# Ten lookup fields, eight blocks: four fields of block 0 split, one-hots made three fields ahead, the last block in another order

## The chip, the cores and the metric

The kernel runs on one core of one Trainium2 chip. The time is that of one execution on the device, in microseconds (us); the kernel before was timed in three runs. Five engines work side by side, each in its own order: TensorE (PE, with its weight loads as PEld), VectorE (DVE), ScalarE (ACT), GpSimd (POOL) and SyncE (SP, which here only issues DMAs). They wait for each other by semaphores.

## The reference

A recommendation tower. For each of 2048 samples 26 embedding rows of 128 numbers are looked up, all pairs of the 27 features (dense features first) are multiplied, and three dense layers follow:

```python
e = stack([tbl_f[ids[:, f]] for f in range(26)], axis=1)       # 2048 x 26 x 128
combined = concatenate([dense[:, None, :], e], axis=1)           # 27 features
inter = einsum('bfd,bgd->bfg', combined, combined)
z = concatenate([dense, inter[:, iu, ju]], axis=1)               # pairs f < g: 351
h = concatenate([z, dense], axis=1)                              # 607
h = maximum(h @ W_top1 + b_top1, 0)                              # 512
h = maximum(h @ W_top2 + b_top2, 0)                              # 256
y = h @ W_top3                                                   # 1
```

All is float32. Ten tables have 1000 rows, the others 1250 to 125000.

## The kernel before, in words

The 2048 samples are worked in eight blocks of 256 (i = 0 to 7; LAST is 7). A block's embeddings are collected in `emb`, 27 features for each sample, and the layers of block i - 1 are worked inside block i.

The ten small tables stay in SBUF and are read by TensorE: a lookup of field k multiplies the table, in 8 chunks of 125 rows, with a one-hot matrix that VectorE makes by comparing ids with row numbers (`make_onehot`, L728). A field's one-hots are two parts of four chunks; the buffer `onehot` has PARTS = 4 of them, so two fields. In block 0 each chunk is one product of plain float32 with `tbl_raw` (L359). Later blocks use the table split into a high and a low part of type float32r and two products for each chunk (L363). ScalarE makes the high part (`make_high`, L570), VectorE the low part (`make_low`, L712); the low part lies where the raw table lay, so it waits until the raw table has been used. Two fields fill a PSUM bank, and ScalarE copies it to `emb` (`place_onehot`, L580).

The other 16 fields are gathered from HBM by POOL, four indirect DMAs for each of 8 groups in a block (L333), up to RING = 6 groups ahead. TensorE transposes a group (`transposes`, L372), ScalarE places it (`place_rows`, L597). In blocks 0 to 6 a group is two fields, in the last block four fields of half the samples.

When all features of a block are placed, TensorE makes the interactions (`grams`, L389, 8 banks), ScalarE copies each bank to `inter` (`copy_grams`, L607), SP stores them to a scratch in HBM in 12 DMAs and reads them back in another order as `x`. VectorE splits x into high and low (`split_x`, L744 and L746); `layer1` on TensorE takes three products for each chunk (L401), ScalarE applies bias and relu (`relu1`, L615), VectorE splits h1 (`split_h1`, L754 and L756), `layer2` follows, then `relu2` (L622) and in the next block `layer3` (L431), whose result VectorE copies (`copy_y`, L762).

TensorE's order in blocks 1 to 6 is: lookups 0, 1, transposes 0, layer 3 of block i - 2, transposes 1, lookups 2, 3, transposes 2, lookups 4, 5, transposes 3, lookups 6, 7, transposes 4, layer 1 of block i - 1, transposes 5, lookups 8, 9, transposes 6, layer 2, transposes 7, grams. The other engines' orders are written out by hand in the same way.

The last block's own layers are worked in two halves of 128 samples (`last_layer1` L453, `last_layer2` L467, `last_layer3` L477) in plain float32, with weights that SP loads again into the space of `emb` (`w1_last`, `w2_last`). SP's order there is: wait for the copies of the first half of the grams, 12 stores, three weight loads, three loads of x; then the second half's stores, of which ScalarE and POOL issue two thirds. `last_layer1(0)` waits for all of these first loads and for `w_last_ready`, a sum of two weight parts that VectorE makes (L815).

Of the kernel before, what the change touches and what calls it, by code (L numbers as in the profile page):

```python
# [14 lines left out]
BLOCK = 2 * HALF  # L15
BLOCKS = BATCH // BLOCK
LAST = BLOCKS - 1
# [7 lines left out]
def build_tower(nc, dense_e, dense_x, gather_ids, onehot_ids, tables, small_tables, row_numbers,  # L25
# [12 lines left out]
    PARTS = 4  # L38
# [25 lines left out]
    with ctx:  # L64
# [34 lines left out]
        h1r = [sb(f"h1_{p}", [128, K1, BLOCK], f32r) for p in ("hi", "lo")]  # L99
# [243 lines left out]
        def _(pe):  # L343
            def lookup(i, k):
                u = k // 2
                if i == 0:
                    pe.wait_ge(raw_loaded[k], 32)
                if i == 1:
                    pe.wait_ge(low_made[k], 1)
                if k % 2 == 0:  # L350
                    wait(pe, onehot_placed, UNITS * i + u - 1)
                b = (UNITS * i + u) % 2
                o = ps_o[b][:, BLOCK * (k % 2):BLOCK * (k % 2 + 1)]
                for q in range(2):
                    part = 2 * (NO * i + k) + q
                    pe.wait_ge(onehot_ready, part + 1)
                    for c in range(PCH):
                        if i == 0:
                            mm = pe.matmul(o, tbl_raw[:, k, PCH * q + c, :],  # L359
                                           onehot[:, part % PARTS, c, :].bitcast(f32),  # L360
                                           start=(q + c == 0), stop=(q == 1 and c == PCH - 1))
                        for p in range(2 if i else 0):
                            mm = pe.matmul(o, tbl[p][:, k, PCH * q + c, :], onehot[:, part % PARTS, c, :],  # L363
                                           start=(q + c + p == 0), stop=(q == 1 and c == PCH - 1 and p == 1))
                    mm.then_inc(onehot_used, 1)
# [137 lines left out]
            for i in range(1, LAST):  # L503
                lookup(i, 0)
                lookup(i, 1)
                transposes(i, 0)
                if i > 1:
                    layer3(i - 2)
                transposes(i, 1)
                lookup(i, 2)  # L510
                lookup(i, 3)
                transposes(i, 2)
                lookup(i, 4)
                lookup(i, 5)
                transposes(i, 3)
                lookup(i, 6)
                lookup(i, 7)
                transposes(i, 4)
                layer1(i - 1, range(K1))
                transposes(i, 5)  # L520
                lookup(i, 8)
                lookup(i, 9)
                transposes(i, 6)
                layer2(i - 1)
                transposes(i, 7)
                grams(i, range(BANKS))
# [13 lines left out]
            for k in range(6, NO):  # L540
                lookup(i, k)
            grams(i, range(BANKS // 2))
            transposes(i, 4)
            layer1(i - 1, range(K1))
            transposes(i, 5)
            transposes(i, 6)
            layer2(i - 1)
# [15 lines left out]
        def _(act):  # L563
# [76 lines left out]
            make_high(3)  # L640
            place_rows(0, 2)
            make_high(4)
            place_onehot(0, 1)
            make_high(5)
            place_rows(0, 3)
            place_onehot(0, 2)
            place_rows(0, 4)
            make_high(6)
            place_rows(0, 5)
            make_high(7)  # L650
            place_onehot(0, 3)
            make_high(8)
            make_high(9)
# [7 lines left out]
            for i in range(1, LAST):  # L661
# [13 lines left out]
                place_rows(i, 6)  # L675
                relu2(i - 1)
                place_rows(i, 7)
# [10 lines left out]
            place_onehot(i, 3)  # L688
            place_onehot(i, 4)
            copy_grams(i, range(BANKS // 2))  # L690
            place_rows(i, 4)
            relu1(i - 1, 0)
            place_rows(i, 5)
            relu1(i - 1, 1)
            place_rows(i, 6)
            place_rows(i, 7)
            relu2(i - 1)
# [8 lines left out]
        def _(dve):  # L706
            def make_low(n):
                high, low, raw = homes_of(n)
                if n < NO:
                    dve.wait_ge(onehot_used, 2 * (n + 1))  # L710
                dve.wait_ge(high_made[n], 1)
                nc.vector.tensor_tensor(low, raw, high.bitcast(f32), ALU.subtract  # L712
                                        ).then_inc(low_made[n], 1)
# [25 lines left out]
            def split_x(m):  # L739
                wait(dve, l1_done, K1 * m)  # L740
# [9 lines left out]
            def split_h1(m):  # L750
                wait(dve, l2_done, K2 * m)
# [30 lines left out]
            for k in range(2, NO):  # L782
                make_onehot(0, k)
                if k < 8:
                    make_low(k - 2)
            make_onehot(1, 0)
            make_low(6)
            add_dense_weights()
            make_low(7)
            make_low(8)  # L790
            make_onehot(1, 1)
            make_low(9)
            for n in (DENSE_ITEM, NO, W2_ITEM):
                make_low(n)
            for i in range(1, BLOCKS):
                make_onehot(i, 2)
# [5 lines left out]
                if i == LAST:  # L802
                    make_onehot(i, 8)
                    make_onehot(i, 9)
                split_x(i - 1)
                if i < LAST:
                    make_onehot(i, 8)
                    make_onehot(i, 9)
                split_h1(i - 1)
                if i < LAST:  # L810
                    make_onehot(i + 1, 0)
                    make_onehot(i + 1, 1)
            copy_y(LAST - 1)
# [3 lines left out]
                                    ).then_inc(w_last_ready, 1)  # L817
            last_relus(0)
# [72 lines left out]
```

## Time and profile before

| | us |
|---|---|
| median of three runs | 380.23 |
| lowest and highest | 379.78 and 381.23 |
| the profiled execution, its time | 382.37 |
| the profiled execution, its span | 380.5 |

The profile is of one execution. Its span is counted from the first to the last recorded instruction, and times in the rows below are microseconds from the start of the span. The mean granted clock of TensorE was 0.991 of full speed. The views that matter are the busy table, the chain of waits (the work that ended last, followed back from the end), the timelines of single engines, and the busy time, granted clock and DMA share of chosen stretches.

### The profile page before, as it was taken

The numbers are of one execution on the slowest core, as the hardware profiler recorded it, in microseconds if no ns is written. First come the engines' busy times: TensorE is split into PE (matmuls) and PEld (weight loads), VectorE is DVE, ScalarE is ACT, GpSimd is POOL, SyncE is SP. The second block draws the span as 40 slices with busy tenths as digits, with TensorE's granted clock in tenths as the row PEclk, the third lists the DMA queues.
The fourth block names the chain that finished last, engine by engine and source line by source line (L and its number), as shares of the span: only waits on it lengthen the run. The fifth ranks groups of instructions, "written<-read, shape, count | busy, mean of one in ns | idle before, by whom it ended". The sixth has DMA issues, their size and how long they took to land.

```text
span 380.5 us, 10237 instructions
## 1 busy us (share of the span) xinstructions
PE 348.3 (92%) x4249; PEld 330.2 (87%) x4249; DVE 257.3 (68%) x796; ACT 142.0 (37%) x227; POOL 252.6 (66%) x265
## 2 busy tenths in 40 slices
PE   1788989899899989999899989999899989999787
PEld 1677879799899989999899989999898989988776
DVE  4679694999359972899169952999089934981122
ACT  2243447333543334334533444333532254224311
POOL 5787777777777777777777777777777777500030
PEclk9999999899999999999999999999999999999899
DMA  7999633643256133633255224443264324403520
GB/s 190 249 265 256 147 84 75 131 126 97 56 105 164 51 100 71 152 101 98 57 121 147 81 74 92 116 118 99 58 139 128 97 57 94 120 12 41 151 58 1
DMA packets 45091, 41.65 MB, mean 109 GB/s; under 512 B 31595, under 2 KB 37021, under 8 KB 45046
## 3 DMA queue, kind: packets, MB, share of 16 engines
q1 hardware_dynamic: 35872, 23.93, 26.3%
q0 software_dynamic: 8368, 16.94, 17.2%
q8 instruction: 33, 0.54, 0.6%
q10 hardware_dynamic: 806, 0.14, 0.2%
q14 instruction: 12, 0.10, 0.1%
HBM read 35.33 MB, written 5.65 MB: 108 GB/s over the span
## 4 chain that ended last, share of the span: by engine, by line
PE 65%; DVE 18%; POOL 6%; ACT 4%; issue 4%; DMA 3%; ACTq 0%
PE ps_o L363 23%; PE ps_m L401 16%; PE ps_g L389 14%; DVE onehot L728 13%; POOL rows L333 6%; PE ps_t L372 4%; PE ps_o L359 3%; DMA rows<-tables,idx 2%; DVE x_lo L746 2%; ACT emb L597 2%; PE ps_m L431 2%; ACT h L622 1%; DVE x_hi L744 1%; PE ps_o L453 1%; DVE w_lo L712 1%
## 5 line engine op out<-in xcount | busy, mean ns | idle before, releaser
L333 POOL DMA_INDIRECT rows<-tables,idx x256 | 249.3, 974 | 81.0 <-issue 76.8
L728 DVE TENSOR_SCALAR onehot<-oh_ids,rownum 125x256 fp32r<-125x256 int16 x640 | 198.1, 383 | 69.9 <-PE ps_o L363 58.2
L363 PE MATMUL ps_o<-onehot,tbl_hi 125*128 125x256 f32 x560 | 144.8, 296 | 2.6 <-DVE onehot L728 1.8
L363 PE MATMUL ps_o<-onehot,tbl_lo 125*128 125x256 f32 x560 | 138.3, 284 | 0.0
L363 PEld LDWEIGHTS ps_o<-onehot,tbl_hi 125*128 125x128 f32 x560 | 107.7, 192 | 8.8 <-DVE onehot L728 4.7
L363 PEld LDWEIGHTS ps_o<-onehot,tbl_lo 125*128 125x128 f32 x560 | 108.0, 193 | 0.0
L580 ACT ACTIVATE emb<-ps_o 128x512 f32<-128x512 f32 x40 | 32.7, 818 | 123.9 <-PE ps_o L363 113.3
L389 PEld LDWEIGHTS ps_g<-emb 128*54 128x54 f32 x2048 | 53.4, 129 | 12.7 <-ACT emb L597 9.7
L389 PE MATMUL ps_g<-emb 128*54 128x54 f32 x2048 | 54.9, 214 | 10.3 <-ACT emb L597 9.2
L597 ACT ACTIVATE emb<-ps_t 128x512 f32<-128x512 f32 x64 | 50.4, 790 | 25.0 <-PE ps_t L372 24.9
L359 PE MATMUL ps_o<-onehot,tbl_raw 125*128 125x256 f32 x160 | 37.9, 394 | 7.9 <-DMA tbl_raw<-small_tables 7.9
L607 ACT ACTIVATE inter<-ps_g 128x432 f32<-128x432 f32 x64 | 34.0, 530 | 26.2 <-PE ps_g L389 24.1
L372 PE MATMUL ps_t<-ident,rows 128*128 128x128 f32 x256 | 38.6, 274 | 4.8 <-DMA rows<-tables,idx 4.8
L359 PEld LDWEIGHTS ps_o<-onehot,tbl_raw 125*128 125x128 f32 x160 | 31.1, 199 | 12.1 <-DMA tbl_raw<-small_tables 7.9
L372 PEld LDWEIGHTS ps_t<-ident,rows 128*128 128x128 f32 x256 | 29.7, 142 | 7.2 <-DMA rows<-tables,idx 4.5
L401 PE MATMUL ps_m<-x_hi,w_hi 128*128 128x256 f32 (+1 forms) x112 | 32.9, 294 | 0.4
L401 PE MATMUL ps_m<-x_lo,w_hi 128*128 128x256 f32 (+1 forms) x112 | 31.7, 283 | 0.0
L401 PE MATMUL ps_m<-x_hi,w_lo 128*128 128x256 f32 (+1 forms) x112 | 31.6, 282 | 0.0
L210 POOL DMA_DIRECT2D last_scratch<-inter x4 | 2.5, 659 | 32.6 <-ACT inter L607 32.6
L401 PEld LDWEIGHTS ps_m<-x_hi,w_hi 128*128 128x128 f32 (+1 forms) x112 | 21.4, 191 | 1.6 <-DVE x_lo L746 1.4
L615 ACT ACTIVATE h<-ps_m,b1s 128x256 f32<-128x256 f32 x28 | 11.7, 470 | 27.4 <-PE ps_m L401 27.4
L401 PEld LDWEIGHTS ps_m<-x_lo,w_hi 128*128 128x128 f32 (+1 forms) x112 | 21.4, 191 | 0.0
(58 smaller groups left out, 235.8 us busy)
## 6 DMA issues: line engine op xcount, KB each, us to landing
oh_ids<-onehot_ids SPq DMA_DIRECT2D x16, 320.0 KB, 3.8
tbl_raw<-small_tables SPq DMA_DIRECT2D x10, 448.0 KB
rows<-tables,idx POOLq DMA_INDIRECT x256
interaction_scratch<-inter SPq DMA_DIRECT2D x28, 91.0 KB
x<-interaction_scratch SPq DMA_DIRECT2D x21, 117.0 KB
interaction_scratch<-inter SPq DMA_DIRECT2D x28, 42.2 KB
interaction_scratch<-inter SPq DMA_DIRECT2D x28, 39.0 KB
dense<-dense_e SPq DMA_DIRECT2D x8, 128.0 KB, 3.3
```

What stands on the lines that cost most here:

```text
L333: pool.indirect_dma_start(rows[:, G % RING, k, :], None, tables[field], bass.IndirectOffsetOnAxis(ap=idx[:, 4 * G + k:4 * G + k + 1], axis=0),
L359: mm = pe.matmul(o, tbl_raw[:, k, PCH * q + c, :], onehot[:, part % PARTS, c, :].bitcast(f32), start=(q + c == 0), stop=(q == 1 and c == P ...
L363: mm = pe.matmul(o, tbl[p][:, k, PCH * q + c, :], onehot[:, part % PARTS, c, :], start=(q + c + p == 0), stop=(q == 1 and c == PCH - 1 and ...
L372: mm = pe.transpose(ps_t[G % 2][:, 128 * k:128 * (k + 1)], rows[:, G % RING, k, :], ident[:, :])
L389: mm = pe.matmul(ps_g[q % 2][GROUP_COLS * j:GROUP_COLS * j + TWIN_COLS, TWIN_COLS * u:TWIN_COLS * (u + 1)], pair, pair, start=True, stop=T ...
L401: mm = pe.matmul(o, w[a][0:r, c, 128 * n:128 * (n + 1)], v[b][0:r, c, :], start=(m == 0), stop=(m == len(terms) - 1))
L431: mm = pe.matmul(ps_m[1][:, t:t + 1], h2[:, c, 128 * t:128 * (t + 1)], w3s[:, c:c + 1], start=(c == 0), stop=(c == K2 - 1))
L580: nc.scalar.activation(emb_view[:, :, f:f + 2], ps_o[U % 2][:, :].rearrange("d (k e) -> d e k", k=2), ACT.Copy).then_inc(onehot_placed, 1)
L597: nc.scalar.activation(dst, src, ACT.Copy).then_inc(rows_placed, 1)
L607: nc.scalar.activation(inter[:, :, :, BANK_PAIRS * q:BANK_PAIRS * (q + 1)], src, ACT.Copy).then_inc(gram_copied, 1)
L615: nc.scalar.activation(h1[:, n, :], ps_m[bank][:, BLOCK * (n % 2):BLOCK * (n % 2 + 1)], ACT.Relu, bias=b1s[:, n:n + 1]).then_inc(h1_ready, 1)
L728: op = nc.vector.tensor_scalar(onehot[:, part % PARTS, c, :], ids, rownum[0:TPART, PCH * q + c:PCH * q + c + 1], None, ALU.is_equal)
```

## The change

- PARTS goes from 4 to 6, so the one-hot buffer holds three fields. The two halves of h1 get no buffers of their own any more: they lie in those of x (`h1r = xr`). `split_x(m)` now waits for layer 2 of the block before instead of layer 1, and `split_h1(m)` waits for all of layer 1 of its own block.
- In block 0 fields 0 to 5 stay in plain float32; fields 6 to 9 use the split tables, which ScalarE and VectorE make ahead of fields 3 to 5.
- VectorE makes the one-hots of fields 0, 1 and 2 of the next block at the end of a block.
- In blocks 1 to 6 transposes 7 stand ahead of layer 2, and ScalarE places group 7 ahead of `relu2`.
- In the last block layer 1 stands ahead of lookups 8 and 9, and the first half of the grams behind transposes 4; layer 2 follows transposes 5. VectorE splits x ahead of one-hots 8 and 9, as in other blocks, and sums the last weights ahead of `copy_y`.

The diff, its core:

```diff
-    PARTS = 4
+    PARTS = 6
+    NATIVE = range(6)
...
-        h1r = [sb(f"h1_{p}", [128, K1, BLOCK], f32r) for p in ("hi", "lo")]
+        h1r = xr
...
             def lookup(i, k):
                 u = k // 2
-                if i == 0:
+                native = i == 0 and k in NATIVE
+                if native:
                     pe.wait_ge(raw_loaded[k], 32)
-                if i == 1:
+                elif i < 2:
                     pe.wait_ge(low_made[k], 1)
...
-                        if i == 0:
+                        if native:
...
-                        for p in range(2 if i else 0):
+                        for p in range(0 if native else 2):
...
                 transposes(i, 6)
+                transposes(i, 7)
                 layer2(i - 1)
-                transposes(i, 7)
                 grams(i, range(BANKS))
...
             lookup(i, 5)
             transposes(i, 3)
-            for k in range(6, NO):
-                lookup(i, k)
+            lookup(i, 6)
+            lookup(i, 7)
+            layer1(i - 1, range(K1))
+            lookup(i, 8)
+            lookup(i, 9)
+            transposes(i, 4)
             grams(i, range(BANKS // 2))
-            transposes(i, 4)
-            layer1(i - 1, range(K1))
             transposes(i, 5)
+            layer2(i - 1)
             transposes(i, 6)
-            layer2(i - 1)
             transposes(i, 7)
             grams(i, range(BANKS // 2, BANKS))
...
             place_rows(0, 1)
-            make_high(3)
+            make_high(6)
             place_rows(0, 2)
-            make_high(4)
             place_onehot(0, 1)
-            make_high(5)
+            make_high(7)
+            make_high(8)
             place_rows(0, 3)
+            make_high(9)
             place_onehot(0, 2)
             place_rows(0, 4)
-            make_high(6)
+            make_high(3)
             place_rows(0, 5)
-            make_high(7)
             place_onehot(0, 3)
-            make_high(8)
-            make_high(9)
+            make_high(4)
+            make_high(5)
...
                 place_rows(i, 6)
+                place_rows(i, 7)
                 relu2(i - 1)
-                place_rows(i, 7)
                 copy_grams(i, range(BANKS))
...
             place_onehot(i, 3)
+            relu1(i - 1, 0)
+            relu1(i - 1, 1)
             place_onehot(i, 4)
+            place_rows(i, 4)
             copy_grams(i, range(BANKS // 2))
-            place_rows(i, 4)
-            relu1(i - 1, 0)
             place_rows(i, 5)
-            relu1(i - 1, 1)
+            relu2(i - 1)
             place_rows(i, 6)
             place_rows(i, 7)
-            relu2(i - 1)
...
-                if n < NO:
+                if n in NATIVE:
                     dve.wait_ge(onehot_used, 2 * (n + 1))
...
             def split_x(m):
-                wait(dve, l1_done, K1 * m)
+                wait(dve, l2_done, K2 * m)
...
             def split_h1(m):
-                wait(dve, l2_done, K2 * m)
+                dve.wait_ge(l1_done, K1 * (m + 1))
...
-            for k in range(2, NO):
+            make_onehot(0, 2)
+            make_onehot(0, 3)
+            make_low(0)
+            make_onehot(0, 4)
+            make_onehot(0, 5)
+            make_low(1)
+            make_low(2)
+            for k in range(6, NO):
+                make_low(k)
                 make_onehot(0, k)
-                if k < 8:
-                    make_low(k - 2)
+            for k in range(3, 6):
+                make_low(k)
             make_onehot(1, 0)
-            make_low(6)
             add_dense_weights()
-            make_low(7)
-            make_low(8)
             make_onehot(1, 1)
-            make_low(9)
+            make_onehot(1, 2)
             for n in (DENSE_ITEM, NO, W2_ITEM):
                 make_low(n)
             for i in range(1, BLOCKS):
-                make_onehot(i, 2)
                 if i > 1:
                     copy_y(i - 2)
                 place_dense(i)
                 for k in range(3, 8):
                     make_onehot(i, k)
-                if i == LAST:
-                    make_onehot(i, 8)
-                    make_onehot(i, 9)
                 split_x(i - 1)
-                if i < LAST:
-                    make_onehot(i, 8)
-                    make_onehot(i, 9)
+                make_onehot(i, 8)
+                make_onehot(i, 9)
                 split_h1(i - 1)
                 if i < LAST:
-                    make_onehot(i + 1, 0)
-                    make_onehot(i + 1, 1)
-            copy_y(LAST - 1)
+                    for k in range(3):
+                        make_onehot(i + 1, k)
             dve.wait_ge(gram_copied, BANKS * LAST + BANKS // 2)
             nc.vector.tensor_tensor(w1_last[:, PAIR_CHUNKS, :], w1r[0][:, PAIR_CHUNKS, :].bitcast(f32),
...
+            copy_y(LAST - 1)
             last_relus(0)
```

## Rows read from the trace of the kernel before

**Rows 1.** The page, busy us, share of the span and instructions of each engine.

```profile
PE 348.3 (92%) x4249; PEld 330.2 (87%) x4249; DVE 257.3 (68%) x796; ACT 142.0 (37%) x227; POOL 252.6 (66%) x265
```

**Rows 2.** Chain of waits, block 2: start us, us, engine, tile, line, instructions.

```profile
106.31 4.03 PE ps_o L363 x32
...
127.30 4.94 PE ps_m L401 x39
...
132.68 3.83 PE ps_o L363 x32
...
136.96 2.88 PE ps_m L401 x24
...
141.49 6.82 PE ps_g L389 x256
```

**Rows 3.** Chain of waits, blocks 0 and 1.

```profile
42.76 6.91 PE ps_o L359 x32
...
67.26 2.45 DVE onehot L728 x8
...
94.55 0.44 PE ps_t L372 x4
```

**Rows 4.** Chain of waits, end of block 6 and the last block.

```profile
309.49 6.82 PE ps_g L389 x256
...
339.47 0.93 issue
340.40 3.52 PE ps_g L389 x128
...
353.24 4.58 PE ps_m L401 x24
...
364.34 3.82 PE ps_o L453 x32
```

**Rows 5.** TensorE's timeline, blocks 0 and 1: start, us, instructions [idle before, releaser].

```profile
38.04 3.62 PE L359 MATMUL ps_o<-onehot,tbl_raw 125*128 125x256 f32 x16
42.10 0.66 PE L372 MATMUL ps_t<-ident,rows 128*128 128x128 f32 x4 [0.44 <-DMA rows<-tables,idx]
...
68.60 0.36 PE L363 MATMUL ps_o<-onehot,tbl_hi 125*128 125x256 f32 x1 [1.85 <-DVE onehot L728]
```

**Rows 6.** POOL's timeline: the fourth gather of groups 7, 15 and 55.

```profile
44.19 0.95 POOL L333 DMA_INDIRECT rows<-tables,idx  x1 [0.30 <-issue]
...
86.41 0.94 POOL L333 DMA_INDIRECT rows<-tables,idx  x1 [0.30 <-issue]
...
288.58 0.95 POOL L333 DMA_INDIRECT rows<-tables,idx  x1 [0.31 <-issue]
```

**Rows 7.** DMA issues: queue, count, KB each, us from issue to landing.

```profile
last_scratch<-inter POOLq DMA_DIRECT2D x4, 21.1 KB, 2.5
```

**Rows 8.** Stretches: length, busy of PE, PEld, DVE, ACT, POOL; clock, DMA share, GB/s.

```profile
44.00:46.00 2.00, 2.00 (x11) 1.77 (x10) 1.25 (x4) 0.48 (x1) 1.50 (x2) 1.00 0.20 59
...
69.77:73.18 3.41, 3.41 (x17) 3.41 (x17) 3.41 (x12) 0.00 (x0) 2.67 (x3) 0.50 0.66 145
```

**Rows 9.** TensorE's timeline, start of layer 2 in the last block.

```profile
353.24 0.58 PE L401 MATMUL ps_m<-h_hi,w_hi 128*128 128x256 f32 x1 [2.11 <-DVE h_lo L756]
```

**Rows 10.** VectorE's timeline, block 2.

```profile
111.60 0.16 DVE L762 COPY ycol<-ps_m 128x2 f32<-128x2 f32 x1 [1.78 <-PE ps_m L431]
...
132.11 0.34 DVE L754 CAST h_hi<-h 128x256 fp32r<-128x256 f32 x1
```

**Rows 11.** SP's timeline, the last block.

```profile
344.52 6.55 SPq L210 DMA_DIRECT2D last_scratch<-inter  x12
```

**Rows 12.** Stretches at the end, columns as in rows 8.

```profile
352.00:358.00 6.00, 4.76 (x28) 4.76 (x28) 1.11 (x4) 0.66 (x2) 0.00 (x0) 0.72 0.90 237
358.00:360.00 2.00, 1.25 (x42) 1.01 (x42) 0.00 (x0) 1.37 (x3) 0.00 (x0) 1.00 0.05 8
...
364.00:367.00 3.00, 2.66 (x24) 2.69 (x25) 0.23 (x1) 0.00 (x0) 1.87 (x3) 1.00 0.67 116
```

## The prediction

> **What bounds the kernel now.** The busy table comes first: TensorE is busy for 92% of 380.5 us and no other engine for more than 68% [rows 1], so the question is where TensorE's order still waits. The chain of waits answers by block. Block 2 runs from 106.31 to 148.31, 42.00 us, and its chain goes from lookups through VectorE's one-hots and x split into layer 1, then lookups 8 and 9, layer 2, ScalarE, and the grams [rows 2]. Layer 2 ends at 139.84 and the grams start at 141.49: 1.65 us, of which 0.44 is the eighth set of transposes (a set: [rows 3]) and the rest ScalarE's relu2 and placement. In block 0 the chain holds POOL's gathers and native lookups; out of block 0 it goes through VectorE [rows 3]. In the last block the chain shows which work stands ahead of the first-half grams, whose copies release the last stores and loads [rows 4].
>
> **Block 0: four split fields.** Two native lookups take 6.91 us, 3.45 each [rows 3]; two split ones 3.83, 1.92 each [rows 2]. The change saves 1.53 us a field on TensorE. What hides: field 6. It ends at 41.7 now, and transposes 5 start at 42.10, when their rows land [rows 5]. With the split it ends at 39.96 and the transposes still wait for 42.10. Fields 7 to 9 give 3 x 1.53 = 4.6 us if rows 6 and 7 are there. The last gather of group 7 is issued at 44.19 [rows 6]. A POOL transfer took 2.5 us to land at the end of the kernel [rows 7]; the last gather of group 5, two groups or ten microseconds earlier in POOL's order, took 8 on a crowded queue (used at 42.10 [rows 5]). With 2.5 group 7 is there at 46.7, with 8 at 52.2; it will be wanted at 48.8. I take 2.5, as the DMA engines' share is down to 0.20 by 44 to 46 us [rows 8]; 8 would cost 3.4 us. Group 6 is wanted 2.4 us before group 7 and issued 5 us before it, so it is there sooner.
> The highs and lows of fields 6 to 9 move ahead. Their cover is that TensorE wants the first of them only at 38.04 [rows 5], and that VectorE, busy for 68% [rows 1], waits for TensorE's native lookups until then: no cost. Without that cover each microsecond that a low is late would be one on TensorE.
> The wait before transposes 5 grows from 0.44 to 2.1 us. Two waits of that size, 1.85 and 2.11 us [rows 5, 9], were followed by a granted clock of 1.2 GHz for some 3.4 us [rows 8]; layer 2 then took 4.58 us where it takes 2.88 [rows 2, 4]. I charge one such loss, 1.7 us (bounds 0 and 1.7). Block 0 gains 4.6 - 1.7 = 2.9 us.
>
> **Into block 1: three one-hots ahead.** After the last weight split VectorE makes the one-hots of field 2, 2.45 us [rows 3], while TensorE waits 1.85 us for them [rows 5]. With six parts they are made ahead, in idle time, and everything behind them on VectorE, up to the x split that layer 1 ends on, comes 2.45 us sooner. Block 1 is 2.9 + 2.45 = 5.35 us early.
> In later blocks I give this edit nothing. VectorE already waits 1.78 us at copy_y for layer 3 [rows 10], after making field 2; now it waits longer at the same place and starts field 3 at the same time, which excludes a gain.
> Sharing x's buffers makes split_h1 wait for all of layer 1. VectorE reaches it at 132.11 [rows 10] and layer 1 ends at 132.24 (127.30 + 4.94) [rows 2]: 0.15 us. Behind it stand four splits and three one-hot fields, and layer 2 asks for the splits only at 136.96. Without that cover 0.15 us a block.
>
> **Blocks 1 to 6: transposes 7 ahead of layer 2.** The 0.44 stays, the remaining 1.2 us go: ScalarE places group 7 while layer 2's 2.88 us run. I take 1.15 for the 0.04 to 0.05 of a hand-over; 6 x 1.15 = 6.9 us. What is late next is relu2, now ahead of the gram copies in ScalarE's order; it runs beside the first of eight banks, 6.82 / 8 = 0.85 us of grams [rows 2], so the first copy has little to wait for; without that cover some 0.1 a block (estimate).
> The other thing that is late next is POOL, whose gathers don't get faster: five blocks between 86.41 and 288.58, 40.43 us a block [rows 6], against 42.00 - 1.15 = 40.85 on TensorE. Group 15 lands at 86.41 + 2.5 = 88.9. Block 1's eighth transposes move to just behind 94.55 + 0.44 [rows 3], less 5.35: 89.6. So they clear by 0.7 us, and 0.4 more each block. This is also a stop: without the clock loss in block 0 they would be due at 87.9 and wait 1.0, so that loss costs only 0.7 of its 1.7. By block 7 the gain is 5.35 + 6.9 = 12.25 us.
>
> **The last block.** It begins at 316.31, where block 6's grams end (309.49 + 6.82). Now first-half grams start 24.09 us into it, at 340.40, and their copies end 28.2 in, where SP starts its stores at 344.52 [rows 4, 11]. After the change layer 1 goes first. It ends 25.93 us in, as in block 2 [rows 2]; two lookups 3.83, placing 0.93, half the grams 3.52, the last copy 0.6: 34.8, or 6.6 later. Behind these copies SP has 12 stores, 6.55 us of issues [rows 11], and then the last weights and x. Bytes still move between 358 and 360, at 0.05 of the DMA engines, when nothing but these loads is outstanding [rows 12]: I put their landing at 360.0, 15.5 us after the copies (bounds 13.5 and 15.5). Now that is hidden, as last_layer1 starts at 364.34, 48.03 in. After the change the loads are there at 34.8 + 15.5 = 50.3, and TensorE, which has only layer 2, three sets of transposes, half the grams and layer 3 left, some 10 us, is ready at about 44. It waits 6 us, and starts 2.3 later than now.
> The weights' sum on VectorE ahead of copy_y ends the 0.90 us before 364.34 [rows 4], but the loads cover that: nothing. If the loads came early it would give 0.9.
> Two terms more. The second half's stores now start about 9 us after the first half's copies, and so in the middle of the loads; in the trace they have the DMA engines to themselves, 0.67 of 3 us, 2.0 us of work [rows 12]. Two thirds of them, ScalarE's and POOL's, can come in between: 0 to 1.35, of which I take half, 0.7, since no row shows the two together. The Trainium skill's page DMA: Bandwidth & Descriptors, section Issuing engines are not separate DMA queues, says that transfers issued from different engines run on the same 16 DMA engines and interleave. By that rule the term would be the whole 1.35 and the sum 0.65 us higher; no run here shows it yet.
> After a wait of 6 us the clock should be low: 1.7 us again (0 to 1.7, a longer low stretch up to 2.5). The last block costs 2.3 + 0.7 + 1.7 = 4.7 us.
>
> **Sum.** 380.5 - 12.25 + 4.7 = 372.95 us of span. The median of the runs, 380.23, lies 0.27 below the span of the profiled execution, so 372.7 us.
>
> **Rivals.** (1) The loads are in time, because the stores ahead of them need less than 6.55 us: then last_layer1 starts at 44 instead of 48, and 380.23 - 12.25 - 4.0 gives 364.0. Against it: the 12 issues stand in SP's order ahead of the loads [rows 11]. Chance 0.06. (2) The gram wait is not removed but replaced, by relu2 ahead of the copies or by group 7 landing late: 6.9 us less gain, 379.6. Against it: 2.88 us of cover. Chance 0.06. (3) Slower: at last_layer1, the last weights and x are held up by the second half's stores. The forecast has them land 15.5 + 0.7 = 16.2 us after the first copies; each microsecond more adds one, from 25.6 on the kernel is slower by 0.5%, and at 26 the time is 382.5. For it: the DMA engines' share is 0.90 while these loads run [rows 12]. Against it: the stores are 2 us of work. Chance 0.04. (4) POOL is the bound in the middle: its issues come later than now, block 1's eighth transposes wait 3 to 4 us, and with only 0.4 us of margin a block this isn't won back: 376.3. Chance 0.12. (5) Neither wait lowers the clock and the stores don't interfere: 372.7 - 0.7 - 1.7 - 0.7 = 369.6. Chance 0.10.
>
> **How the numbers follow.** Forecast, 370.5 to 375: 0.62. The range takes in (4) and (5) and leaves out (1), (2) and (3): 369.0 to 376.8. A measurement of this kernel can tell some 0.5%, 1.9 us: faster 0.90 (forecast, 1, 4, 5), same 0.06 (2), slower 0.04 (3).
>
> **What would show it.** In the profile after: transposes 5 of block 0 still at 42.1 with about 2 us idle; the grams of block 0 at 50.5 to 52.2 instead of 55.13; block 1's first one-hot wait gone; blocks of about 40.9 us with grams right behind layer 2; copy_y still waiting; in block 7 stores at 34.8 and last_layer1 after an idle of 6 us that ends on a load. It is wrong if rows of groups 6 or 7 land late, if blocks stay at 42, or if last_layer1 waits for nothing.

## The result, and the profile after

| | before | after |
|---|---|---|
| median of the runs, us | 380.0 (379.28 to 381.23, 4 runs) | 374.82 (373.78 to 375.77, 4 runs) |
| profiled execution, us (span) | 382.37 (380.5) | 375.77 (373.9) |
| ratio, 95% interval | | 0.986 [0.9822, 0.9897] |
| start of block 0's grams, of block 7, of last layer 1 | 55.13, 316.31, 364.34 | 50.18, 304.88, 355.77 |

The change made the kernel 5.2 us faster; 7.5 were forecast. Measured again later, beside the runs that take its parts away, it had 375.1 beside 381.85, 0.9814 [0.9771, 0.9856], some 7 us. TensorE's share of the span is what it was; the page's busy table of after, as in [rows 1]:

```profile
PE 342.8 (92%) x4249; PEld 326.6 (87%) x4249; DVE 258.2 (69%) x796; ACT 142.7 (38%) x227; POOL 250.9 (67%) x265
```

Blocks 0 to 2 in TensorE's timeline of after (start, us, engine, line, instructions, idle before and its releaser); the first row answers to [rows 5]:

```profile
41.76 0.66 PE L375 MATMUL ps_t<-ident,rows 128*128 128x128 f32 x4 [1.72 <-DMA rows<-tables,idx]
...
50.18 2.04 PE L392 MATMUL ps_g<-emb 128*54 128x54 f32 x71 [1.13 <-ACT emb L602]
...
88.03 0.66 PE L375 MATMUL ps_t<-ident,rows 128*128 128x128 f32 x4 [0.53 <-DMA rows<-tables,idx]
...
130.78 0.73 PE L375 MATMUL ps_t<-ident,rows 128*128 128x128 f32 x4 [1.91 <-DMA rows<-tables,idx]
```

Block 0's grams start 4.95 us sooner, and the wait for a one-hot at the start of block 1 (1.85 us in [rows 5]) is gone. In its place the moved transposes wait for GpSimd's gathers: 0.53 us in block 1, 1.91 in block 2. The chain of waits of after (start us, us, what) shows what the second did, beside two blocks without it; it answers to [rows 2]:

```profile
85.36 1.09 POOL rows L335
...
125.61 5.12 DMA rows<-tables,idx
131.51 4.30 PE ps_m L404 x24
135.81 6.78 PE ps_g L392 x256
...
214.43 2.87 PE ps_m L404 x24
217.30 6.75 PE ps_g L392 x256
...
254.84 2.87 PE ps_m L404 x24
257.71 6.76 PE ps_g L392 x256
...
298.12 6.76 PE ps_g L392 x256
```

Grams stand right behind layer 2 everywhere: the 1.65 us between them are gone. But in block 2 the fourth gather of the group, issued at 125.61, was 5.12 us under way, and layer 2 behind that wait took 4.30 us instead of 2.87. The stretches of after (columns as in [rows 8]) show the clock behind three waits (first, second and last row) and what the DMA engines did in the last of these waits (third row):

```profile
41.76:43.50 1.74, 1.74 (x15) 1.74 (x16) 1.74 (x7) 0.82 (x1) 1.13 (x3) 1.00 0.38 118
131.22:134.64 3.42, 3.42 (x18) 3.42 (x17) 3.28 (x11) 0.82 (x1) 2.50 (x4) 0.50 0.19 49
348.80:355.77 6.97, 0.00 (x1) 0.03 (x1) 0.16 (x1) 0.00 (x0) 2.40 (x4) 0.81 0.98 229
353.09:359.92 6.83, 4.15 (x19) 4.18 (x20) 0.00 (x0) 0.00 (x0) 0.59 (x1) 0.50 0.46 90
```

VectorE now waits where it was said to wait, for layer 3 at copy_y (its waits in after: us in total, times, longest):

```profile
DVE ycol L767 <- PE ps_m L434: 71.9, 7, 13.4
```

The last block, first SP's timeline of after, then its chain; they answer to [rows 11] and [rows 4]:

```profile
339.39 7.18 SPq L212 DMA_DIRECT2D last_scratch<-inter  x12
...
347.79 2.58 SPq L225 DMA_DIRECT2D x<-last_scratch  x3
```

```profile
335.27 3.54 PE ps_g L392 x128
...
349.59 6.04 DMA x<-last_scratch
...
355.77 5.80 PE ps_o L456 x32
```

Block 7 starts at 298.12 + 6.76 = 304.88, its stores 34.5 us in, and last layer 1 50.9 us in, where x has landed, 16.3 us behind the copies. While TensorE waited for it, the DMA engines were busy at 0.98. Last layer 1 then takes 5.80 us instead of 3.82, at 1.2 GHz until 359.92.

### The profile page after: what moved, and what is told of

It reads as the page before. It is cut to its first block, busy times and chain, and to the rows that moved or that the text cites. A ratio compares the mean times of both kernels' runs of the same rounds, so it can differ in the third digit from the quotient of the medians.

```text
span 373.9 us, 10234 instructions
## 1 busy us (share of the span) xinstructions
PE 342.8 (92%) x4249; PEld 326.6 (87%) x4249; DVE 258.2 (69%) x796; ACT 142.7 (38%) x227; POOL 250.9 (67%) x265
## 4 chain that ended last, share of the span: by engine, by line
PE 51%; POOL 25%; issue 9%; DVE 8%; DMA 4%; SPq 3%; ACT 0%
POOL rows L335 25%; PE ps_o L366 21%; PE ps_m L404 12%; PE ps_g L392 10%; DVE onehot L733 6%; PE ps_t L375 4%; SPq L212 2%; DMA x<-last_scratch 2%; PE ps_o L456 2%; DMA rows<-tables,idx 1%; PE ps_m L434 1%; DVE x_lo L751 1%; PE ps_o L470 1%; DMA idx<-gather_ids 1%; PE ps_t L456 1%
## 5 line engine op out<-in xcount | busy, mean ns | idle before, releaser
L366 PE MATMUL ps_o<-onehot,tbl_hi 125*128 125x256 f32 x592 | 151.6, 294 | 1.0
L366 PE MATMUL ps_o<-onehot,tbl_lo 125*128 125x256 f32 x592 | 144.8, 282 | 0.0
L404 PE MATMUL ps_m<-x_hi,w_hi 128*128 128x256 f32 (+1 forms) x168 | 50.2, 299 | 0.3
L404 PE MATMUL ps_m<-x_lo,w_hi 128*128 128x256 f32 (+1 forms) x168 | 48.2, 287 | 0.0
L404 PE MATMUL ps_m<-x_hi,w_lo 128*128 128x256 f32 (+1 forms) x168 | 48.1, 286 | 0.0
L404 PEld LDWEIGHTS ps_m<-x_hi,w_hi 128*128 128x128 f32 (+1 forms) x168 | 32.8, 195 | 1.7 <-DVE x_lo L751 1.6
L404 PEld LDWEIGHTS ps_m<-x_lo,w_hi 128*128 128x128 f32 (+1 forms) x168 | 32.9, 196 | 0.0
L404 PEld LDWEIGHTS ps_m<-x_hi,w_lo 128*128 128x128 f32 (+1 forms) x168 | 32.8, 195 | 0.0
L362 PE MATMUL ps_o<-onehot,tbl_raw 125*128 125x256 f32 x96 | 23.3, 400 | 8.4 <-DMA tbl_raw<-small_tables 8.4
L362 PEld LDWEIGHTS ps_o<-onehot,tbl_raw 125*128 125x128 f32 x96 | 19.0, 203 | 11.1 <-DMA tbl_raw<-small_tables 8.4
```

Source lines behind the costliest of these rows:

```text
L362: mm = pe.matmul(o, tbl_raw[:, k, PCH * q + c, :], onehot[:, part % PARTS, c, :].bitcast(f32), start=(q + c == 0), stop=(q == 1 and c == P ...
L404: mm = pe.matmul(o, w[a][0:r, c, 128 * n:128 * (n + 1)], v[b][0:r, c, :], start=(m == 0), stop=(m == len(terms) - 1))
```

## The experiments

Theory: the moved transposes bring 1.3 us a block, the new last block gives 5 us of it back because stores and loads of x start later, and GpSimd's gathers have no slack left in blocks 1 and 2. Rivals are with each run. Every ratio is against the kernel before on the same chip (medians 381.85 to 382.09).

**One part alone: the transposes.** The kernel before with that part of the change, on TensorE and the like on ScalarE:

```diff
-                layer2(i - 1)
                 transposes(i, 7)
+                layer2(i - 1)
                 grams(i, range(BANKS))
...
-                relu2(i - 1)
                 place_rows(i, 7)
+                relu2(i - 1)
                 copy_grams(i, range(BANKS))
```

> The kernel before with one part of the change: the last transposes (and ScalarE's placement of their rows) ahead of layer 2 in blocks 1 to 6. Theory: each of these six blocks is 1.3 us shorter (42.03 to 40.7), GpSimd has slack here, since block 0 is as slow as before, and nothing is given back: block 6's grams start at 301.5 us instead of 309.49, and the time is 8 us below that of the kernel before, 0.979. By the prediction's term, 6.9 us: 0.982. Rival, relu2 ahead of the gram copies takes the place of the wait: no difference, 1.0.

Measured: 374.16, ratio 0.98 [0.9764, 0.9837]. Its chain in block 2 has no gather in it and layer 2 at full clock, and block 6's grams start at 301.52, 7.97 before [rows 4]:

```profile
134.89 0.88 PE ps_t L372 x8
135.76 2.87 PE ps_m L401 x24
138.63 6.24 PE ps_g L389 x234
...
301.52 4.50 PE ps_g L389 x167
```

So 7.97 / 6 = 1.33 us a block, or 1.28 without the 0.29 us by which block 0 was shorter in this execution (its grams start at 54.84), and this one part alone gives as much as the whole change. What the split, the one-hots and the last block add to it comes out at nothing.

**One part alone: the last block.** The kernel before with the last block's new order on TensorE, ScalarE and VectorE only:

```diff
+            lookup(i, 6)
+            lookup(i, 7)
+            layer1(i - 1, range(K1))
+            lookup(i, 8)
+            lookup(i, 9)
+            transposes(i, 4)
             grams(i, range(BANKS // 2))
...
```

> The kernel before with only the last block in the new order. Theory (the new order costs): last_layer1 starts 50.9 instead of 48.0 us after block 6's grams end, after an idle of some 7 us that ends on a load, and runs 2.0 us longer at the lower clock: 380.0 + 4.9 = 384.9 us. Rival (the new order costs nothing by itself, only with the earlier start of the block): 379 to 380.5 us.

Measured: 387.6, ratio 1.015 [1.0093, 1.0207]: 5.6 us slower. TensorE's timeline at last layer 1:

```profile
366.10 1.19 PE L453 MATMUL ps_o<-x,emb 128*128 128x128 f32 x4 [6.00 <-DMA x<-last_scratch]
```

The wait of 6 us is there without any other part of the change, and last layer 1 begins 49.6 us into the block, where it was 48.0 before.

**The change with the old last block.** The same edit taken back (the weights' sum stays ahead of copy_y):

> The changed kernel with only its last block put back into the order of before (layer 1 and layer 2 behind the first half of the grams); the sum of the last weights stays ahead of copy_y. Theory (the new order of the last block costs, because the last weights and x hang on the copies of the first half of the grams): last_layer1 starts some 47.1 us after block 6's grams end (48.0 before, less the 0.9 for the sum) instead of 50.9, at full clock, which saves another 2.0: 374.8 - 5.8 = 369.0 us. Rival (the new order is right, what is missing of the gain was lost in the middle blocks): last_layer1 no earlier, 374 to 376 us.

Measured: 369.93, ratio 0.9683 [0.9628, 0.9738]: 0.9683 / 0.9814 = 0.987 of the changed kernel, 5 us less. The SP row and last layer 1 in the timelines of this run; the second waits for nothing:

```profile
332.48 6.56 SPq L212 DMA_DIRECT2D last_scratch<-inter  x12
```

```profile
351.32 3.82 PE L456 MATMUL ps_o<-x,emb 128*128 128x128 f32 x32
```

Both runs say the same: the reordered last block costs 5 us. Last layer 1 began 48.25 us into the block, not at the expected 47.1: the wait of 0.90 us for the weights' sum is gone, but the first half's grams started 25.3 us into the block, where it was 24.1 before. Beside the transposes alone, this kernel has the split and the one-hots on top: 0.9683 / 0.98 = 0.988, some 4.5 us.

**SP's weights ahead of its stores.** Changed kernel, three loads of weights moved in front of the twelve stores:

```diff
-            store_last(sp, 0, [(b, s) for b in range(len(PIECES)) for s in range(QUADS)])
             sp.dma_start(w1_last[0:112, 0:PAIR_CHUNKS, :], w1_pairs[0:112]).then_inc(w_last_loaded, 16)
...
+            store_last(sp, 0, [(b, s) for b in range(len(PIECES)) for s in range(QUADS)])
```

> The changed kernel with SP's three loads of the last weights ahead of the 12 stores of the first half instead of behind them. Theory (x lands late because it queues behind 1.2 MB of weights): the weights move beside the issues of the stores, x lands some 12.5 instead of 16.2 us after the first half's copies, last_layer1 starts 3.7 us sooner: 371.1 us. Rival (x lands late because of SP's issues and of the second half's stores in between): x lands as now or 1 us later, 374.5 to 376 us.

Measured: 374.6, ratio 0.9804 [0.9743, 0.9865], as the changed kernel. SP's timeline, and the end of the wait in the chain:

```profile
339.30 8.69 SPq L212 DMA_DIRECT2D last_scratch<-inter  x12
348.03 2.99 SPq L225 DMA_DIRECT2D x<-last_scratch  x3
```

```profile
350.23 2.38 DMA x<-last_scratch
...
352.75 6.79 PE ps_o L456 x32
```

The first half's copies end at 338.11 here, so x landed 14.5 us behind them (350.23 + 2.38 = 352.61), where the two executions of the changed kernel had 16.3 and 16.8: about half of the 3.7 us that the theory expected. The stores' issue grew from 7.18 to 8.69 us with the weights' bytes under way, which is near the other half. Little of it reached the end: last layer 1 still waited 4.46 us and then took 6.79 us, where it took 5.80 in the changed kernel. So the order in one queue does move the landing of x, by some 2 us, but in this order of the block the runs show no gain from it.

**The changed kernel once more.**

> The changed kernel itself, once more, beside the runs that take one part of it back on the same chip. Every theory expects 0.982 to 0.987 of the kernel before. What is looked for is block 2: if the wait of its last transposes for the gather and the layer 2 behind it at a low clock (1.91 and 4.30 us against 2.87) belong to the kernel, they are there again, and layer 2 of block 2 takes over 4 us; if they were that one execution's, they are not.

Measured: 375.1, ratio 0.9814 [0.9771, 0.9856]. TensorE's timeline:

```profile
42.37 1.11 PE L375 MATMUL ps_t<-ident,rows 128*128 128x128 f32 x4 [2.78 <-DMA rows<-tables,idx]
...
129.60 1.17 PE L375 MATMUL ps_t<-ident,rows 128*128 128x128 f32 x8
```

and the stretch behind the first wait, columns as before:

```profile
41.76:45.00 3.24, 2.63 (x13) 2.63 (x14) 2.15 (x4) 0.81 (x1) 2.47 (x3) 0.50 0.85 250
```

Here block 0 has the low clock of the prediction, its grams start at 52.04, and block 2 runs through: its grams start at 133.63, 2.2 us earlier than in the first execution (135.81) although block 0 was 1.9 us later. So the 4.30 us layer 2 belonged to one execution, and the two losses stand in for one another: block 0 slow, or block 2. The wait ahead of last layer 1 ended on another load than in the first execution, on the last of the weights, as the chain shows:

```profile
346.24 8.60 DMA emb<-w
355.03 5.82 PE ps_o L456 x32
```

**Block 0 unsplit again.**

```diff
-    NATIVE = range(6)
+    NATIVE = range(10)
```

(with the highs and lows in the order of before)

> The changed kernel with all ten lookups of block 0 whole again, as before. Theory that GpSimd's gathers are the bound of blocks 0 to 2: the first half of block 0 is slower by the 4.6 to 5.0 us that the split took out, but GpSimd goes through its gathers in the same time, so that the gather waits in front of the last transposes of blocks 1 and 2 (0.53 and 1.91 us) and the low clock behind the second (1.43 us) are gone: 4.95 - 3.9 = some 1 us slower than the changed kernel, 0.985 to 0.99 of the kernel before. Rival, the terms of the sum simply add up: 4.95 us slower than the changed kernel, 0.995 to 1.0 of the kernel before.

Measured: 375.92, ratio 0.9854 [0.9815, 0.9893], 0.8 us above the changed kernel on the same chip. Its chain at block 0 and block 2:

```profile
54.44 5.60 PE ps_g L392 x209
...
132.06 0.88 PE ps_t L375 x8
132.94 2.86 PE ps_m L404 x24
135.80 4.20 PE ps_g L392 x156
```

Block 0's grams start 4.26 us later than in the first execution of the change, and block 2's at the same time, 135.80 against 135.81. By the ratios the split is worth 1.5 us with some 2 either way, which leaves out the 4.95 that the rival asks for: beside the first execution its gain is gone by block 2, beside the second 2.2 us of it are left there.

**Two fields of one-hots ahead.**

```diff
-    PARTS = 6
+    PARTS = 4
...
-                    for k in range(3):
+                    for k in range(2):
```

> The changed kernel with two fields of one-hots made ahead instead of three (and with buffers of its own for h1, since four parts leave room for them). Theory that the gathers are the bound of blocks 1 and 2: the wait of 2.45 us for the first one-hot of block 1 comes back, but the gathers get that much ahead, and the waits of 0.53 and 1.91 us and the low clock behind them go: -1.4 to 0 us against the changed kernel. Rival, the terms add up: 2.45 us slower than the changed kernel, 0.989 to 0.993 of the kernel before.

Measured: 376.78, ratio 0.9894 [0.9853, 0.9936]: 1.7 us above the changed kernel by the medians, 3 by the ratios. (The edit also gives h1 its own buffers back, and the two splits their old waits.) TensorE's timeline in block 1:

```profile
64.79 0.48 PE L366 MATMUL ps_o<-onehot,tbl_hi 125*128 125x256 f32 x1 [1.93 <-DVE onehot L733]
```

My theory fell here: the terms add up, and the one-hots are worth about their 2.45 us. From block 0's grams (51.22) to block 1's (94.35) it is 43.13 us, where the second execution of the change, its block 0 at the low clock too, took 40.78: 2.35 us. Since the second execution of the change had no long gather wait in block 2, there was none to be won back.

**Transposes 7 behind layer 2 in blocks 1 and 2 only.**

```diff
+                if i > 2:
+                    transposes(i, 7)
                 layer2(i - 1)
+                if i <= 2:
+                    transposes(i, 7)
```

> The changed kernel with transposes 7 back behind layer 2 in blocks 1 and 2 alone, where they waited for gathers (0.53 and 1.91 us, the second followed by a low clock that cost layer 2 1.4 us). Theory (in these two blocks the gathers are the bound, so the move brings nothing there): those 3.9 us go and 2 x 1.15 come back, 374.8 - 1.5 = 373.3 us. Rival (the move is worth 1.15 us in every block, the waits are chance): 374.8 + 2.3 = 377.1 us.

Measured: 375.01, ratio 0.982 [0.977, 0.987]. TensorE's waits for gathers went from 8.2 us in 7 to (us in total, times, longest):

```profile
PE ps_t L375 <- DMA rows<-tables,idx: 3.5, 4, 1.9
```

The waits behind block 0 are gone, and the 2.6 us that two blocks of 1.3 would be worth are not missed: the ratio is that of the changed kernel, though its interval reaches 2 us either way. The traces tell more: from block 0's grams to block 2's it is 83.78 us here (50.47 to 134.25), 85.63 in the first execution of the change, which waited for gathers, and 81.59 in the second, which didn't. So the theory holds beside the first and the rival beside the second.

**Group 7 off GpSimd.**

```diff
+            for k in range(4):
+                sp.dma_start(rows[:, 1, k, :], tables[14 + k // 2][0:128, :]).then_inc(group7_loaded, 16)
...
+                    if G == 7:
+                        continue
```

> The changed kernel, but the four gathers of group 7, the last of block 0, are taken off GpSimd: SP fills their buffer with four plain loads of the first 128 rows of the same tables (so the rows of two fields of block 0 are not the ones that the reference looks up). All later gathers are issued 5 us sooner. Theory that the gathers take part of block 0's gain back: the waits for gathers ahead of the last transposes of blocks 1 and 2 are gone, blocks 1 to 6 take 40.6 to 40.75 us each from the start, and block 6's grams start at 294.0 to 296.2 us (50.2 to 52.0 us, by the clock in block 0, plus 6 x 40.65 to 40.7) where the changed kernel had 298.05 and 296.44; the time is 1 to 4 us below the changed kernel's 375, some 0.974 to 0.980 of the kernel before. Rival, the gathers cost nothing that counts and the blocks are bound by TensorE's order alone: 0.981 to 0.986, as the changed kernel.

Measured: 373.45, ratio 0.9774 [0.974, 0.9809]: 1.6 us below the changed kernel, inside the theory's range, though the interval touches the rival's. In the profiled execution block 0 was the slow one (grams at 52.40), as in the second execution of the change, and the blocks up to the last run alike: its block 6 grams start at 296.44, outside the theory's 294.0 to 296.2 and as in that execution (296.51). So the size of the gathers' share is not settled by it; beside an execution that had no gather wait, the trace shows no gain.

**An order of the last block without the wait.** On the old last block: half the grams right behind the rows of field 4, layer 1 in two halves around the next transposes, layer 2 behind the second half of the grams, third-piece stores and one load of x on GpSimd, and the weights ahead of the stores on SP.

```diff
             transposes(i, 4)
+            grams(i, range(BANKS // 2))
             transposes(i, 5)
-            layer1(i - 1, range(K1))
...
+            layer1(i - 1, range(K1 // 2))
             transposes(i, 7)
+            layer1(i - 1, range(K1 // 2, K1))
...
-            store_last(sp, 0, [(b, s) for b in range(len(PIECES)) for s in range(QUADS)])
             sp.dma_start(w1_last[0:112, 0:PAIR_CHUNKS, :], w1_pairs[0:112]).then_inc(w_last_loaded, 16)
...
+            store_last(sp, 0, [(b, s) for b in range(2) for s in range(QUADS)])
...
+            pool.wait_ge(gram_copied, BANKS * LAST + BANKS // 2)
+            store_last(pool, 0, [(2, s) for s in range(QUADS)])
+            load_last_x(pool, 0, 1)
```

> The changed kernel with the last block in another order: the first half's grams as early as before (right behind the transposes of rows 4), the rows of field 7 and layer 1 split around them as the changed kernel does, the stores of the last block's third piece and one load of x on GpSimd's queue instead of SP's, and the weights ahead of the stores on SP. Theory, the last block is bound by the chain copies, stores, loads of x in the changed kernel and by TensorE's work once that chain starts early enough: last layer 1 begins some 41 us after the end of block 6's grams and the span is 361 us (363 us of device time), 6 to 7 below the run that has the last block's old order (369.9). Rival, x lands too late even so, since the stores and loads share queues with the issue of each other: last layer 1 begins at 45 us or later, and the time is 366 to 370 us.

Measured: 365.79, ratio 0.9596 [0.9556, 0.9636], the fastest version here: 9 us below the change, 4 below the old last block. SP's timeline and TensorE's:

```profile
333.69 7.71 SPq L212 DMA_DIRECT2D last_scratch<-inter  x8
...
342.05 1.75 SPq L222 DMA_DIRECT2D x<-last_scratch  x2
```

```profile
346.06 1.13 PE L456 MATMUL ps_o<-x,emb 128*128 128x128 f32 x8 [0.48 <-DMA x<-last_scratch]
```

The wait is 0.48 us and the clock stays at 2.4 GHz. Last layer 1 begins 42.9 us into the block, between the theory's 41 and the rival's 45, and the time lies between the theory's 363 and the rival's 366 to 370.

**The same order with all on SP's queue, stores first.** Two things differ from the run before: the third piece's stores and one load of x go back to SP, and the weights go back behind the stores.

```diff
-            pool.wait_ge(gram_copied, BANKS * LAST + BANKS // 2)
-            store_last(pool, 0, [(2, s) for s in range(QUADS)])
-            load_last_x(pool, 0, 1)
...
+            store_last(sp, 0, [(b, s) for b in range(len(PIECES)) for s in range(QUADS)])
```

> The last block's order of the run without a wait at the end (365.8 us), but with stores, weights and loads of x on SP's queue alone, stores first, as in the changed kernel. Theory, SP's twelve issues ahead of the loads are worth 2 to 3 us: x lands 15.5 to 16.3 us after the first half's copies instead of 13.4, so that last layer 1 begins 2.1 to 2.9 us later, and behind a wait of that length at a low clock (2 us): 368 to 371 us. Rival, the order of the engines is all that counts and the queue nothing: 365 to 366.5 us.

Measured: 370.52, ratio 0.9724 [0.9668, 0.9779]. TensorE's timeline, and the row of x in the chain:

```profile
348.73 1.63 PE L456 MATMUL ps_o<-x,emb 128*128 128x128 f32 x7 [2.34 <-DMA x<-last_scratch]
```

```profile
343.94 4.66 DMA x<-last_scratch
348.73 5.44 PE ps_o L456 x32
```

The copies ended 36.0 us after the start of block 6's grams in this run and 36.1 in the one before; from them to the landing of x it is 15.3 us here and 13.4 there. The 1.9 us, and 1.6 more in the last layer 1 behind the wait (5.44 against 3.81), belong to GpSimd's share and the place of the weights together; no run has the two apart in this order. In the changed kernel the weights ahead of the stores brought 1.8 to 2.3 us with all on SP (14.5 against 16.3 and 16.8), so the weights may be most of it. What is left of the gain over the change is the order's. Over the old last block (369.93) the order alone, at 370.52, has no gain that these runs show.

## Why the prediction was right, and where it missed

*The sum.* The forecast span was 372.95 and the profiled executions had 373.9 and 373.2; block 7 was to start at 316.31 - 12.25 = 304.06 and did at 304.88 and 303.26. In the second execution the steps were met too: block 1's grams 6.64 us sooner than before and block 2's 7.86, where 2.9 + 2.45 + 1.15 = 6.5 and 7.65 were forecast. In the first it was in part luck: block 0 gave 4.95 us instead of 2.9, and block 2 lost 3.3 that were not in the sum. The time, 374.82, lies 2.1 above the 372.7. Of that, 0.95 is span. The other 1.2 is the last step of the sum, in which the median was put 0.27 below the span: the profiled execution of before, 382.37, was 2.4 us above the median of its runs, the one of after 0.95 above, and both take 1.9 us more than their spans. A gain worked out in a profile should be taken off like from like.

*Block 0.* Positions nearly held: transposes 5 at 41.76 and 42.37, grams at 50.18 and 52.04, where 50.5 to 52.2 were forecast. The low clock, charged in full, was there in one execution of the change and not in the other, so the true charge is between the two bounds.

*The gathers.* This step failed. It took the 2.5 us of a plain store at the kernel's end [rows 7] for the landing of a gather, and let the margin grow by 0.4 us a block. Group 15 did land in 2.7 us (issued at 85.36, used from 88.03), but group 23 took 5.12, and its wait and slow layer 2 cost block 2 1.91 + 1.43 = 3.3 us. It is the fourth rival's place with another mechanism: GpSimd issued in time, and the rows were longer under way. That the fast block 0 would be stopped by gathers was seen; the size was put at 1.0 us. Six executions have the change's order up to block 6: the two of the change and those with weights first, the old last block, no wait at the end, and its order on SP alone. In us, with the granted clock from the start of transposes 5 of block 0 to 45 us:

| execution | clock | block 0's grams | waits for gathers in blocks 1, 2 | group 23, issue to use | block 6's grams |
|---|---|---|---|---|---|
| change, first | 1.00 | 50.18 | 0.53, 1.91 | 5.17 | 298.12 |
| order on SP alone | 1.00 | 50.62 | 0.60, 2.32 | 5.57 | 297.30 |
| weights first | 0.55 | 51.07 | 0.58, 1.40 | 4.66 | 296.85 |
| no wait at the end | 0.63 | 51.70 | none | at most 3.9 | 296.37 |
| old last block | 0.50 | 51.93 | none | at most 3.5 | 296.32 |
| change, second | 0.50 | 52.04 | none | at most 3.5 | 296.51 |

The three with the earlier block 0 waited in both blocks and were the later ones at block 6, so what block 0 won there was lost again, and more.

*One-hots.* 2.45 us forecast, 1.7 to 3 measured by undoing it. *Transposes.* 1.15 us a block forecast, 1.3 alone; the second rival, relu2 ahead of the copies, has no support. In blocks 1 and 2 of the change nothing of it is left where the gathers came late, and 2.2 us for the two (83.78 - 81.59) where they did not; the times do not tell them apart. *Shared buffers.* No wait for the splits of h1 stands in TensorE's list, as forecast.

*The last block.* Forecast to cost 4.7 us; it cost (373.9 - 304.88) - (380.5 - 316.31) = 4.8 in the profile, and 5 to 5.6 in the runs. The terms held too: copies at 34.5 for 34.8, last layer 1 at 50.9 for 51.0, the clock 2.0 for 1.7. I had the last of the loads land 16.2 us behind the copies; it was 16.3 in the first execution, x, and 16.8 in the second, a weight. By the rule of the Trainium skill (DMA: Bandwidth & Descriptors, Issuing engines are not separate DMA queues), that DMAs of all issuing engines interleave on the same DMA engines, my estimate was 16.85. Between the two the trace doesn't decide.

*What stays open.* Why a gather of the same group takes at most 3.5 us in one execution and over 5 in another: in the six executions it goes with an early block 0, but the cause is not shown. Nor how much of the split's 3 to 5 us the gathers take on average: the runs put the split at 1.5 us with some 2 either way, and with a group less for GpSimd the time falls by 1.6 with an interval that reaches the changed kernel's.

## What to carry to other kernels

When stores and loads behind a stage decide where a kernel ends, keep that stage first in the last block, whatever order serves the blocks ahead of it: here that reorder gave back 5 of the 12 us that the other parts won. Another order that kept it first won 4 more, but only with the weights loaded ahead of the stores and a third of the stores on GpSimd; the order alone did not. Before work is moved ahead of a transfer, compare the period of the engine that issues the transfers with that of the engine that uses them; when they are within some per cent (here 125.61 - 85.36 = 40.25 and 40.7 us a block), a gain upstream can be taken back, as in the three executions with the early block 0. Test parts alone: one part gave as much as all four together.

## What the runs showed of the hardware

The clock did not follow the length of a wait. In the run with all on SP's queue TensorE waited 2.07 and 2.32 us for rows and stayed at 2.4 GHz; behind 1.91 us in the changed kernel it was at 1.2 GHz, and in the run without a wait at the end, which waited 2.33 us in block 0, the granted clock from 42 to 45 us was 0.61 of full speed. Timeline and stretches of the run on SP's queue:

```profile
42.22 0.66 PE L375 MATMUL ps_t<-ident,rows 128*128 128x128 f32 x4 [2.07 <-DMA rows<-tables,idx]
...
131.81 0.66 PE L375 MATMUL ps_t<-ident,rows 128*128 128x128 f32 x4 [2.32 <-DMA rows<-tables,idx]
```

```profile
41.76:45.00 3.24, 2.78 (x24) 2.78 (x25) 2.22 (x5) 0.99 (x2) 2.55 (x3) 1.00 0.78 221
...
131.00:135.00 4.00, 3.19 (x27) 3.19 (x28) 4.00 (x14) 0.84 (x1) 2.84 (x4) 1.00 0.19 50
```

An issue on SP has no fixed price: twelve stores took 6.56 us, 7.18 and 8.69, and eight took 7.71 with weights ahead of them and GpSimd's stores beside them. The Trainium skill (DMA: Bandwidth & Descriptors, Issuing engines are not separate DMA queues) says that several issuing engines save only sequencer time, usually little beside the transfer; the trace agrees as far as it goes: with the weights ahead of the stores in both, x landed 14.5 us behind the copies with all on SP and 13.4 with GpSimd's share, at most 1.1 us apart in orders of the block that differ otherwise.
